# Interleaving layer 1's key projection with layer 0's output projection in a two-layer transformer kernel

## What was changed

K1's units go into the output projection's loop. The order on TensorE is now d0, d1, k0, d2, d3, k1, k2, k3 (d: a block of the output projection, k: a block of K1), on four banks in turn. VectorE does three scales of a block's norm after the block that follows, the other three later; the squares of K1 go to a buffer of their own, SQK. The loads of X1's blocks 2 and 3 are issued by quarters, each behind the subtracts of its two chunks. K1 and Q1 are split in halves of 1024 tokens, and other buffers move. The gate stage comes ahead of the values stage. WK1 is loaded after the second residual instead of the eighth, WQ1 only after the gate stage (its place is WMX's).

```
+    SQK = ar.place("SQK", [128, EC, 512], BF16, 165 * KB)
+    K1 = [ar.place("K1a", [128, EC, 1024], BF16, 145 * KB),
+          ar.place("K1b", [128, EC, 1024], BF16, 0)]
+    WMX = ar.place("WMX", [128, EC, D], BF16, 97 * KB)
     WQ1 = ar.place("WQ1", [128, EC, D], BF16, 97 * KB)
...
+    for what, n in (("d", 0), ("d", 1), ("k", 0), ("d", 2), ("d", 3), ("k", 1), ("k", 2),
+                    ("k", 3)):
+        DK_ORDER += [(what, n * EC + oc) for oc in range(EC)]
+    DK_BANK = {unit: q % 4 for q, unit in enumerate(DK_ORDER)}
...  run_sync
+        def next_blocks(n):
+            e.wait_ge(d_ev, EC * (n - 1))
+            load_g(n)
+            e.wait_ge(x1sq, EC * (n - 1))
+            e.wait_ge(d_park[n % 2], 16)
+            for q, (own, pool) in enumerate(((2, 0), (3, 1), (5, 1), (6, 2))):
+                e.wait_ge(l_sub, 6 * (n - 2) + own)
+                if 2 * (n - 2) + pool:
+                    e.wait_ge(l_sp, 2 * (n - 2) + pool)
+                load_quarter(n, q)
+        park(0)
+        next_blocks(2)
+        park(1)
+        next_blocks(3)
+        park(2)
+        park(3)
...
+        e.wait_ge(d_park[1], 32)
         e.wait_ge(x1sq, 32)
-        e.wait_ge(st_mm, 32)
+        e.wait_ge(l_sub, 24)
+        e.wait_ge(l_sp, 8)
         e.dma_start(out=WMX[:], in_=wmix_d).then_inc(d_wmx, 16)
...  run_gpsimd
-        e.wait_ge(x1d, 8)
+        e.wait_ge(x1d, 2)
         for h in range(2):
             e.dma_start(out=WK1[h][:], ...
-        e.wait_ge(d_park[1], 32)
-        e.wait_ge(x1sq, 32)
-        e.wait_ge(l_sub, 24)
+        e.wait_ge(g1_mm, 32)
         e.dma_start(out=WQ1[:], in_=w1(Wq1_d)).then_inc(d_w1q, 16)
...  run_tensor
+        def k1_unit(q, u):
+            n, oc = u // EC, u % EC
+            if oc == 0:
+                t.wait_ge(l_xn, 6 * (n + 1))
+                t.wait_ge(l_xp, 2 * (n + 1))
+            bank_read(q)
+            for j in range(EC):
+                mm = t.matmul(BK(q % 4), WK1[j // 4][:, j % 4, ts(oc, 128)],
+                              XN1[:, j, ts(n, 512)], start=(j == 0), stop=(j == EC - 1))
+            mm.then_inc(k1_mm, 1)
...
+        for q, (what, u) in enumerate(DK_ORDER):
+            if what == "d":
+                project_out(q, u)
+                lagging.append(u)
+            else:
+                k1_unit(q, u)
+            if lagging and (what == "k" or len(lagging) > 3):
+                norm_sums(lagging.pop(0))
+            if what == "k" and u in (23, 31):
+                k_squares(u // EC - 2)
...  the gate stage, with k_squares(2) and (3) behind its units 2 and 10, then the values stage
...  run_vector
+        for r in range(1, 16):
             gated(r)
             residual(r - 1)
             if r == 8:
                 reciprocals(4 * HP - 1)
+            if r == 11:
+                variance(0)
+            if r >= 13:
+                scale(0, r - 13)
+        residual(15)
+        for i in range(3, 6):
+            scale(0, i)
+        divide(4 * HP - 1)
+        variance(1)
+        for i in range(3):
+            scale(1, i)
+        gated(16)
+        for r in range(17, 32):
+            gated(r)
+            residual(r - 1)
+            if r in (18, 20, 22):
+                scale(1, (r - 12) // 2)
+            if r == 27:
+                variance(2)
+            if r >= 29:
+                scale(2, r - 29)
         residual(31)
         for i in range(3, 6):
             scale(2, i)
         variance(3)
+        k_square(0)
         for i in range(6):
             scale(3, i)
+        for n in range(1, 4):
+            k_square(n)
...  run_scalar
+        for r in range(16):
+            copies(r)
+            if r == 10:
+                moments(0)
+            if r == 11:
+                roots(0)
+        for u in range(8):
+            keys(u)
+            if u == 3:
+                moments(1)
             if u == 4:
+                roots(1)
+        for r in range(16, 32):
+            copies(r)
+            if r == 26:
+                moments(2)
+            if r == 27:
+                roots(2)
+        for u in range(8, 32):
+            keys(u)
+            if u == 11:
                 moments(3)
-            if u == 5:
+            if u == 13:
                 roots(3)
```

More of the change, by code:

```diff
@@ L294, in build @@
     MB = ar.place("MB", [128, 512], F32, 203 * KB)
-    K1 = ar.place("K1", [128, EC, T], BF16, 0)
+    SQK = ar.place("SQK", [128, EC, 512], BF16, 165 * KB)
+    K1 = [ar.place("K1a", [128, EC, 1024], BF16, 145 * KB),
+          ar.place("K1b", [128, EC, 1024], BF16, 0)]
     VO = ar.place("VO", [128, TTILES, D], BF16, 32 * KB)
     ET1 = ar.place("ET1", [128, 2, TTILES, 512], BF16, 65 * KB)
+    WMX = ar.place("WMX", [128, EC, D], BF16, 97 * KB)
     WQ1 = ar.place("WQ1", [128, EC, D], BF16, 97 * KB)
@@ L302, in build @@
     G1 = ar.place("G1", [128, EC, T], BF16, 113 * KB)
-    WVO = ar.place("WVO", [128, EC, D], BF16, 145 * KB)
-    Q1 = ar.place("Q1", [128, EC, T], BF16, 145 * KB)
-    WMX = ar.place("WMX", [128, EC, D], BF16, 177 * KB)
+    Q1 = [ar.place("Q1a", [128, EC, 1024], BF16, 16 * KB),
+          ar.place("Q1b", [128, EC, 1024], BF16, 161 * KB)]
+    WVO = ar.place("WVO", [128, EC, D], BF16, 177 * KB)
     QSQB = ar.place("QSQB", [128, 4, 512], F32, 177 * KB)
@@ L329, in build @@
     d_sum, d_sc, d_rc, d_rb = sem("d_sum"), sem("d_sc"), sem("d_rc"), sem("d_rb")
-    d_x1 = [sem("d_x1a"), sem("d_x1b")]
+    d_x1 = [[sem(f"d_x1{b}{q}") for q in range(4)] for b in "ab"]
     d_g = [sem("d_ga"), sem("d_gb")]
@@ L388, in build @@
     BLOCK_AT = {block_end(yq): yq for yq in range(4 * HP)}
+    DK_ORDER = []
+    for what, n in (("d", 0), ("d", 1), ("k", 0), ("d", 2), ("d", 3), ("k", 1), ("k", 2),
+                    ("k", 3)):
+        DK_ORDER += [(what, n * EC + oc) for oc in range(EC)]
+    DK_BANK = {unit: q % 4 for q, unit in enumerate(DK_ORDER)}
     def diagonal(g):
@@ L463, in recips_in, with load_quarter @@
                             ).then_inc(d_rb, 16)
+        def load_quarter(n, q):
+            e.dma_start(out=X1[n % 2][:, 2 * q:2 * q + 2, :],
+                        in_=xT_d[n, :, 2 * q:2 * q + 2, :]).then_inc(d_x1[n % 2][q], 16)
         def load_x1(n):
             for q in range(4):
-                e.dma_start(out=X1[n % 2][:, 2 * q:2 * q + 2, :],
-                            in_=xT_d[n, :, 2 * q:2 * q + 2, :]).then_inc(d_x1[n % 2], 16)
+                load_quarter(n, q)
         def merged_spill(n):
@@ L523, in run_sync, with park @@
                 load_g(1)
-        for n in range(4):
+        def park(n):
             e.wait_ge(x1d, EC * (n + 1))
             e.dma_start(out=x1park_d[n], in_=X1[n % 2][:]).then_inc(d_park[n % 2], 16)
[L527 to L538, removed]
+        def next_blocks(n):
[7 more added lines that the diff above has]
+                    e.wait_ge(l_sp, 2 * (n - 2) + pool)
+                load_quarter(n, q)
+        park(0)
[4 more added lines that the diff above has]
+        park(3)
+        for i in range(4):
+            e.wait_ge(d_wvs[i], 16 * 4)
         e.wait_ge(y_n, 4 * HP)
+        e.dma_start(out=WVO[:], in_=wvo_d).then_inc(d_wvo, 16)
+        e.wait_ge(d_park[1], 32)
         e.wait_ge(x1sq, 32)
-        e.wait_ge(st_mm, 32)
+        e.wait_ge(l_sub, 24)
+        e.wait_ge(l_sp, 8)
         e.dma_start(out=WMX[:], in_=wmix_d).then_inc(d_wmx, 16)
@@ L852, in norm_sums, with bank_read, project_out @@
                      start=(oc == 0), stop=(oc == EC - 1)).then_inc(st_mm, 1)
-        for r in range(32):
+        def bank_read(q):
+            if q < 4:
+                t.wait_ge(expd, 2 * NG)
+                return
+            what, u = DK_ORDER[q - 4]
+            t.wait_ge(d_ev if what == "d" else k1_ev, u + 1)
+        def project_out(q, r):
             n, oc = r // EC, r % EC
@@ L857, in run_tensor @@
                 t.wait_ge(y_n, 4 * (HP - 1) + n + 1)
-            t.wait_ge(*((expd, 2 * NG) if r < 4 else (d_ev, r - 3)))
+            bank_read(q)
             for c in range(EC):
-                mm = t.matmul(BK(r % 4), WO0[:, c, ts(oc, 128)], Y[c][:, ts(n, 512)],
+                mm = t.matmul(BK(q % 4), WO0[:, c, ts(oc, 128)], Y[c][:, ts(n, 512)],
                               start=(c == 0), stop=(c == EC - 1))
             mm.then_inc(d_mm, 1)
[L863 to L878, removed]
+        def k1_unit(q, u):
[3 more added lines that the diff above has]
+                t.wait_ge(l_xp, 2 * (n + 1))
+            bank_read(q)
+            for j in range(EC):
+                mm = t.matmul(BK(q % 4), WK1[j // 4][:, j % 4, ts(oc, 128)],
+                              XN1[:, j, ts(n, 512)], start=(j == 0), stop=(j == EC - 1))
+            mm.then_inc(k1_mm, 1)
         def k_squares(n):
@@ L885, in k_squares @@
                     mm = t.matmul(BK(6, n * 4 + tl, n * 4 + tl + 1),
-                                  SQ1[:, j, ts(tl, 128)], ones[:, 0:1],
+                                  SQK[:, j, ts(tl, 128)], ones[:, 0:1],
```

(61 more changed lines are left out.)

## What the kernel has to compute

```
# layer 0
xn = layernorm(x)
s  = causal_attention(xn) @ Wo0.T + bo0
x  = x + s * silu(ffn(xn))
# layer 1
xn = layernorm(x)
q, k, v = xn @ Wq + bq, xn @ Wk + bk, xn @ Wv + bv
scores  = exp(-(sum(q*q) + sum(k*k) - 2 q k^T))
s  = softmax(scores) @ v @ Wo + bo
g  = silu(sum_k w[k] * (xn @ W[ids[k]].T + b[ids[k]]))
x  = x + s * g
```

## The kernel as it stood

| what | before |
|---|---|
| time, median of 3 | 1582.09 us (1581.77 to 1819.39) |
| the profiled execution: its time, its span | 1583.19 us, 1581.7 us |
| cores, span | 1566.8 to 1581.7 us |
| granted TensorE clock, mean by core | 0.986 to 0.992 |
| TensorE matmul busy | 1479.0 us, 94% |
| VectorE, ScalarE, GpSimd busy | 700.3 us (44%), 645.9 us (41%), 165.5 us (10%) |

### Profiler output for the unedited kernel

How to read it: one execution, slowest core, us unless ns; L and a number is a source line. 1 busy time by engine, 2 the same in 40 slices (tenths; PEclk the granted TensorE clock), 3 DMA queues, 4 the chain that set the end, 5 groups by cost and what they waited for, 6 DMA issues and landing times.

```text
span 1581.7 us, 22369 instructions; the slowest of 8 cores (1566.8 to 1581.7 us)
## 1 busy us (share of the span) xinstructions
PE 1479.0 (94%) x7232; PEld 650.8 (41%) x7376; DVE 700.3 (44%) x1218; ACT 645.9 (41%) x901; POOL 165.5 (10%) x249
## 2 busy tenths in 40 slices
PE   2999999999999999999999799955999999999998
PEld 1543444444444444444444344422444444444443
DVE  3544545546335355465551122655433002445555
ACT  2523455544444545545445333433410332633330
POOL 0101011010110110101102000143500000000000
PEclk9999999999999999999999999988999999999999
DMA  8544555555465655555557752654500001022223
GB/s 172 128 97 74 118 111 117 108 120 106 105 140 134 125 109 118 111 118 104 120 101 132 156 124 64 181 172 160 160 1 0 1 0 54 8 67 75 71 75 81
DMA packets 88800, 158.85 MB, mean 100 GB/s; under 512 B 19360, under 2 KB 29736, under 8 KB 87280
## 3 DMA queue, kind: packets, MB, share of 16 engines
q0 software_dynamic: 29520, 54.54, 22.8%
q1 hardware_dynamic: 58880, 102.84, 21.4%
q10 hardware_dynamic: 288, 0.03, 0.0%
HBM read 186.47 MB, written 25.43 MB: 134 GB/s over the span
## 4 chain that ended last, share of the span: by engine, by line
PE 82%; DMA 7%; DVE 4%; issue 3%; ACT 2%; SPq 1%; POOL 1%; DVEq 0%; ACTq 0%; POOLq 0%
PE PS L750 20%; PE PS L760 9%; PE PS L964 7%; PE PS L810 7%; PE PS L928 7%; PE PS L684 6%; PE PS L793 4%; PE PS L911 3%; PE PS L901 3%; PE PS L938 3%; PE PS L874 3%; PE PS L663 3%; DMA WV<-Wv0b 2%; PE PS L730 2%; DMA recs<-rc 1%
## 5 line engine op out<-in xcount | busy, mean ns | idle before, releaser
L1311 ACT ACTIVATE ET<-PS,negB 128x1024 bf16<-128x1024 f32 (+1 forms) x320 | 311.5, 1025 | 298.1 <-PE PS L793 298.1
L750 PE MATMUL PS<-XN,WR 128*128 128x512 bf16 x1494 | 354.9, 379 | 7.5 <-DVE mx L1028 2.3
L750 PEld LDWEIGHTS PS<-XN,WR 128*128 128x128 bf16 x1536 | 142.5, 98 | 191.0 <-issue 36.9
L760 PE MATMUL PS<-H,WR 128*128 128x512 bf16 x746 | 177.5, 379 | 2.6 <-DVE mx L1028 0.8
L810 PE MATMUL PS<-ET,VX 128*65 128x512 bf16 (+3 forms) x640 | 144.4, 348 | 0.0
L1300 ACT ACTIVATE TH<-PS 128x512 f32<-128x512 f32 x128 | 76.3, 597 | 157.5 <-PE PS L750 97.5
L1043 DVE SCALAR_TENSOR_TENSOR PB<-TH,PS 128x512 bf16<-128x512 f32 x96 | 65.9, 687 | 124.0 <-ACT TH L1300 124.0
L684 PE MATMUL PS<-XN,WR 128*128 128x512 bf16 x496 | 116.3, 379 | 3.4 <-issue 1.1
L928 PE MATMUL PS<-Q,K 128*128 128x512 bf16 x502 | 114.2, 379 | 2.1 <-ACT ET L1405 1.6
L964 PE MATMUL PS<-ET,VO 128*128 128x512 bf16 x501 | 113.7, 379 | 0.6
L760 PEld LDWEIGHTS PS<-H,WR 128*128 128x128 bf16 x768 | 71.4, 98 | 94.6 <-issue 16.8
(11 more groups left out here) (124 smaller groups left out, 1492.4 us busy)
## 6 DMA issues: line engine op xcount, KB each, us to landing
WLAND<-WselT SPq DMA_DIRECT2D x128, 256.0 KB, 3.8
WR<-wgb POOLq DMA_DIRECT2D x48, 256.0 KB, 4.2
WR<-wub POOLq DMA_DIRECT2D x48, 256.0 KB, 3.8
WR<-wdb POOLq DMA_DIRECT2D x48, 256.0 KB, 5.6
XL<-x SPq DMA_DIRECT2D x16, 512.0 KB, 6.7
RB<-recs SPq DMA_DIRECT2D x64, 128.0 KB, 3.7
X<-x1park SPq DMA_DIRECT2D x32, 256.0 KB, 3.8
outT<-X SPq DMA_DIRECT2D x32, 256.0 KB, 3.2
```

The source lines that it names most:

```text
L750: mm = t.matmul(FB(n), W[:, k, :], XN[:, k, ds(hf * 1024 + b * 512, 512)], start=(k == 0), stop=(k == EC - 1))
L760: mm = t.matmul(FB(n), W[:, k, :], H[:, hc, ts(b, 512)], start=(hc == 0), stop=(hc == HCH - 1))
L1311: s.activation(ET[:, g % 2, a, :, c0:512], PS3[:, 2 * a:2 * a + 2, c0:512], AF.Exp, bias=negB[:, 2 * hp + a:2 * hp + a + 1], scale=0.125). ...
```

## Forecast, written ahead of the run

TensorE was taken to bound the kernel, 94% of the span. Of about 45 us lost, about 29 us would be left after the load waits went and a new idle came: saving 16 us, 1566 us, range 1551 to 1575.

## On the chip

The kernel now needs 1.7% less time.

The changed kernel takes 1554.64 us (median of 4 runs, 1553.18 to 1557.66). Before it was 1581.93 us beside it; the ratio is 0.9833, 95% interval 0.9813 to 0.9854. That is 27 us, or 1.7%, faster. Slow runs, such as one of the kernel before at 1819.39 us, count in the medians here and in the experiments, but not in the ratios.

A forecast was written before the change was run, and what follows sets the result against it.

The forecast's parts named there:

- Both load stops: Output projection: waits of 13.55 and 13.34 us for the input of blocks 2 and 3 vanish, about 27 us gone.
- A new wait of about 13 us before K1's block 0: K1's block 0 needs all of XN1's block 0: start near 1040 us, about 13 us idle, 2 us slow clock.
- The small stalls that remain: Ends of blocks 1 and 3, where VectorE carries scales beside gated units: stalls of 1 to 1.5 us each remain.
- The loss of the kernel before, put at about 45 us: Waits plus slow matmuls after each gap, up to the first values unit: about 45 us, all on the path.
- Gate, values and queries in the new order, neutral: Stages behind K1: order gate, values, queries looks neutral; loads of WMX and WQ1 have 20 us and more of cover.
- The other side, 1597 us: Quarter loads still late, as XN1 releases them: both 13 us waits stay, the new one on top, about 1597 us.

## Afterwards

### Why the prediction was right, and where it was off

The main cause of the 27 us: in the kernel before, TensorE stopped twice, for 13.55 and 13.34 us, in the output projection, because the fp32 input of token blocks 2 and 3 could be loaded only once the norm had read the last chunk of the block in the same buffer. The change puts a block of K1's matmuls between and loads by quarters, and both stops are gone. Either part removes them: quarter loads alone in the old order brought the kernel to 1560.3 us, the new order with whole loads to 1558.0, both together to 1554.6, from 1582. In the stretch of projection and K1, measured on all eight cores, the three are at 151.6 to 155.6, 149.0 to 150.5 and 149.1 to 150.5 us, from 171.6 to 177.1 (medians of the cores 152.7, 149.8 and 149.6, from 173.7). So beside the new order the quarters show no gain. Beside the quarters the new order is worth about 3 us of this stretch, 0.8 of them a group of K1's squares that has only moved into the next part. It isn't more because the new order brings a wait of its own, 13.19 us. What of the new order gives the 3 us was not run alone: K1's place, VectorE's order of work, or the earlier load of WK1 (with quarter loads alone VectorE waits up to 2.9 us for the gate of block 2, in the changed kernel not at all).

The prediction was 16 us faster, 1566 us, in a range of 1551 to 1575; the measured time lies in the range, near its fast end, at 27 us faster. The mechanism came as forecast, but the saving was sized 11 us too small. Its points:

- Both load stops go. Right. It credited the interleave and the quarters together; it did not say that either would do.
- A new wait of about 13 us before K1's block 0, with the start near 1040 us and 2 us of slow clock. Right: 13.19 us, start at 1039.49, and a first unit of 3.4 us instead of 1.73. With K1's block 0 multiplied from another buffer that is ready long before, this wait is gone, the stretch is 11 us shorter and the kernel takes 1546.2 us, 36 us less than before: the wait is a cost of its own on the path.
- The small stalls that remain. This is the term that was mis-sized: of the 29 us said to be left, 15 were for the new wait and its slow matmuls, which leaves 14 for the small stalls; measured are 7.0 us in six waits, none over 1.9 us, and some 1 us beside them. The 14 were what was left over of a loss put at 45 us, not a sum of the stalls. The kernel before had 13.4 us of small waits beside its two stops, the six below among them:

```profile
1029.32 0.38 PE L849 MATMUL PS<-X1BF,ones 128*128 128x512 bf16 x1 [0.76 <-ACT X1SQ L1368]
...
1032.67 0.38 PE L849 MATMUL PS<-X1BF,ones 128*128 128x512 bf16 x1 [1.03 <-ACT X1SQ L1368]
...
1036.51 0.38 PE L851 MATMUL PS<-X1SQ,ones 128*128 128x512 bf16 x1 [1.53 <-ACT X1SQ L1368]
...
1066.28 0.38 PE L849 MATMUL PS<-X1BF,ones 128*128 128x512 bf16 x1 [0.76 <-ACT X1SQ L1368]
...
1069.63 0.38 PE L849 MATMUL PS<-X1BF,ones 128*128 128x512 bf16 x1 [1.03 <-ACT X1SQ L1368]
...
1073.26 0.38 PE L849 MATMUL PS<-X1BF,ones 128*128 128x512 bf16 x1 [1.31 <-ACT X1SQ L1368]
```

The first three fall into the time in which TensorE now waits for the norm anyway; with that wait taken away, waits of 0.76 and 1.03 us stood there again. The other three were in block 2, beside scales of block 1 that VectorE now does before that block or spreads over it. At the start of block 2 TensorE now runs four units ahead before it needs VectorE, and waits 0.43 us.

- The loss of the kernel before, put at about 45 us. A little low: a unit is 1.73 us when nothing waits, a pair of sums 0.43, a group of K1's squares 0.8, so 64 units, 32 pairs and three groups are about 127 us of the 175.1 us on the profiled core, and about 48 us are lost. After, with two groups, it is about 126 of 149.2 us, and 23 are lost. So the forecast had 3 us too little lost before and 6 us too much after, which is 9 of the 11 us that it missed; the other 2 are not placed. The waits alone account for 20.1 us of the gain (40.3 to 20.2); the rest is slow matmuls behind stops that are gone, small gaps and a moved group of squares.
- Gate, values and queries in the new order, neutral. Right: that part takes 417.1 to 418.1 us where it took 416.2 to 417.6, and one group of K1's squares (0.8 us) has moved into it. No wait for WMX or WQ1 shows in the trace.
- The other side, 1597 us, if the quarter loads come late and the stops stay. It fell twice: the loads came in time, and with whole loads, late as ever, the time was still 1558.0 us.

One part of the difference between kernels is not explained by the change: each core begins the output projection at a time between 977 and 991 us, other cores in other runs, and a core that is late there is late at the end. So differences of 3 us between two kernels are better read from the stretch than from the medians.

### What to carry to other kernels

Where two parts of a change can hide the same transfer, run each alone: here a few lines on when the loads go out gave 21 us of the 24 that the stretch gained (some 22 of the 27 by the time of the slowest core), without any new order of the work. And where a block of matmuls is moved forward to fill a gap, add up the chain that makes its input from the rows of the trace before: work that needs what the gap was waiting to finish brings a gap of its own. Matmuls that did not need that input saved a further 11 us in the same place, not the full 15, since 3.4 us of waits for the chain behind it took the place of the gap.

### What the runs showed of the hardware

VectorE's operations with two operands in SBUF take two very different times, by what GpSimd does beside them: the 24 scales of the norm took 0.67 to 1.75 us each with a median of 1.67 in the changed kernel, and residuals 0.68 us alone and up to 1.67 beside a subtract on GpSimd, while the gated units, which read one operand from PSUM, took 0.74 or 0.75 us throughout. The Trainium skill, "SBUF — State Buffer", section "Who interferes with whom", says that a VectorE instruction with two SBUF inputs contends with a GpSimd instruction that reads SBUF, and that one with at most one SBUF input outside the two-port modes does not; these rows agree. It lengthens the chain that K1's block 0 waits for: the scale at 1030.62, begun half a microsecond after a subtract of GpSimd, took 1.75 us.
